# Rank-32 mixing products of two row groups, interleaved pass by pass

### Which function is being tuned?

```python
xxx = xa + sx * maa_x
t = jnp.tanh(xxx @ maa_w1).reshape(B, L, 5, -1)      # five times rank 32
m = jnp.einsum('blfd,fdc->blfc', t, maa_w2)          # the rank-32 products
mw, mk, mv, mr, mg = (m[:, :, j] for j in range(5))
xw = xa + sx * (maa_w + mw)
xk = xa + sx * (maa_k + mk)
xv = xa + sx * (maa_v + mv)
xr = xa + sx * (maa_r + mr)
xg = xa + sx * (maa_g + mg)
...
k = (xk @ Wk.T).reshape(B, L, H, S)
v = (xv @ Wv.T).reshape(B, L, H, S)
r = (xr @ Wr.T).reshape(B, L, H, S)
g = jax.nn.silu(xg @ Wg.T)
w = time_decay + jnp.tanh(xw @ decay_w1) @ decay_w2
```

### What was edited?

The passes of two values of j are issued in turns: keys with values, then receptance with gate, then decay alone as before. For each column block both banks are claimed first, and then each of the three passes is issued for one j and for the other. The order of banks, of VectorE's evictions and of the counts that GpSimd waits for follows. On VectorE the low parts of the first group's weights come two by two behind each pair of rows in place of one behind each, and the low part of the mixed keys, which came after the receptance, comes after the gate; those of values and receptance come after the decay.

```diff
--- before.py
+++ after.py
@@ -57,6 +57,8 @@
 TILES = GROUPS * CT
 ALL_UNITS = GROUPS * UNITS
 MIX_ORDER = [1, 2, 3, 4, 0]
+MIX_PAIRS = [(1, 2), (3, 4), (0,)]
+MIX_TURNS = [(j, ct) for pair in MIX_PAIRS for ct in range(CT) for j in pair]
 LN_EPS, RMS_EPS = 1e-5, 1e-6
 MASKED = 3.0e38
 MEM_AT = 16512
@@ -383,7 +385,7 @@
         rec_stored = sig("rec_stored")
 
         readers = {"rank4": (mix_rank, 1), "rank1": (mix_rank, 2)}
-        readers |= {("mix", j, ct): (mix_scaled, n * CT + ct + 1) for n, j in enumerate(MIX_ORDER) for ct in range(CT)}
+        readers |= {("mix", j, ct): (mix_scaled, n + 1) for n, (j, ct) in enumerate(MIX_TURNS)}
         readers |= {("k", ct): (k_ready, ct + 1) for ct in range(CT)} | {("v", ct): (v_ready, ct + 1) for ct in range(CT)}
         readers |= {"dec1": (dec_rank, 1)} | {("r", ct): (r_ready, ct + 1) for ct in range(CT)}
         readers |= {("dec2", ct): (dec_exp, ct + 1) for ct in range(CT)} | {("g", ct): (g_ready, ct + 1) for ct in range(CT)}
@@ -792,14 +794,19 @@
                 if first:
                     pe.wait_ge(mix2_lo.sem, mix2_lo.per)
                 pe.wait_ge(mix_t_lo.sem, mix_t_lo.at(g))
-                for j in MIX_ORDER:
-                    rows_j = slice(MIXR * (j % 4), MIXR * (j % 4) + MIXR)
-                    w, t = (mix2a_s, mix_t4_s) if j < 4 else (mix2b_s, mix_t1_s)
+                for pair in MIX_PAIRS:
                     for ct in range(CT):
-                        ps = ra.claim(pe, g, ("mix", j, ct))
                         cols = slice(ct * P, (ct + 1) * P)
-                        ra.filled(exact(ps[:, 0:GT], (w[0][rows_j, cols], w[1][rows_j, cols]), (t[0][rows_j, :], t[1][rows_j, :]), True, True),
-                                  ("mix", j, ct))
+                        for j in pair:
+                            ra.claim(pe, g, ("mix", j, ct))
+
+                        for a, b in ((0, 0), (1, 0), (0, 1)):
+                            for j in pair:
+                                rows_j = slice(MIXR * (j % 4), MIXR * (j % 4) + MIXR)
+                                w, t = (mix2a_s, mix_t4_s) if j < 4 else (mix2b_s, mix_t1_s)
+                                last = mm(ra.bank(("mix", j, ct))[:, 0:GT], w[a][rows_j, cols], t[b][rows_j, :], start=a + b == 0, stop=b == 1)
+                                if b == 1:
+                                    ra.filled(last, ("mix", j, ct))
                 for n, name in enumerate("kvrg"):
                     if first:
                         pe.wait_ge(kvrg_lo.sem, n + 1)
@@ -1569,7 +1576,7 @@
 
             with pool.Fori(0, GROUPS) as g:
                 for n in range(MIX):
-                    pool.wait_ge(mix_scaled.sem, mix_scaled.at(g, (n + 1) * CT))
+                    pool.wait_ge(mix_scaled.sem, mix_scaled.at(g, MIX_TURNS.index((MIX_ORDER[n], CT - 1)) + 1))
                     m = (mixed_s[n][2] if n < MIX - 1 else mixed_w).rearrange("p c (b l) -> p c b l", b=GB)
                     tt(m, m, ext[:, :, :, 1:LEN + 1], ALU.add).then_inc(mixed_ready.sem, 1)
 
@@ -1694,21 +1701,26 @@
                 for n, t in enumerate((mix_t4_s, mix_t1_s)):
                     dve.wait_ge(mix_t_hi.sem, mix_t_hi.at(g, n + 1))
                     v.tensor_tensor(t[1], t[2], t[0].bitcast(F32), ALU.subtract).then_inc(mix_t_lo.sem, 1)
-                for n, j in enumerate(MIX_ORDER):
-                    dst = mixed_s[n][2] if n < MIX - 1 else mixed_w
-                    if n == MIX - 1:
+                for m, pair in enumerate(MIX_PAIRS):
+                    if m == 2:
 
                         dve.wait_ge(w_ready.sem, w_ready.at(g, 0))
                     for ct in range(CT):
-                        ps = ra.take(dve, g, ("mix", j, ct))
-                        v.scalar_tensor_tensor(dst[:, ct, :], ps[:, 0:GT], vcol(VECS[5 + j], ct), shift[:, ct, :],
-                                               ALU.add, ALU.mult).then_inc(mix_scaled.sem, 1)
-                    if first and n < MIX - 1:
-                        w = w_kvrg_s[n]
-                        dve.wait_ge(kvrg_hi.sem, n + 1)
-                        v.tensor_tensor(w[1], w[2], w[0].bitcast(F32), ALU.subtract).then_inc(kvrg_lo.sem, 1)
-                    if n >= 2:
-                        low_mixed(g, n - 2)
+                        for j in pair:
+                            n = MIX_ORDER.index(j)
+                            dst = mixed_s[n][2] if n < MIX - 1 else mixed_w
+                            ps = ra.take(dve, g, ("mix", j, ct))
+                            v.scalar_tensor_tensor(dst[:, ct, :], ps[:, 0:GT], vcol(VECS[5 + j], ct), shift[:, ct, :],
+                                                   ALU.add, ALU.mult).then_inc(mix_scaled.sem, 1)
+                    if first and m < 2:
+                        for n in (2 * m, 2 * m + 1):
+                            w = w_kvrg_s[n]
+                            dve.wait_ge(kvrg_hi.sem, n + 1)
+                            v.tensor_tensor(w[1], w[2], w[0].bitcast(F32), ALU.subtract).then_inc(kvrg_lo.sem, 1)
+                    if m == 1:
+                        low_mixed(g, 0)
+                low_mixed(g, 1)
+                low_mixed(g, 2)
                 low_mixed(g, 3)
                 if not last_group:
                     centre_1(g + 1)
```

### Where does the old version spend its time?

How to read it: one execution, slowest core, us unless ns; L and a number is a source line. 1 busy time by engine, 2 the same in 40 slices (tenths; PEclk the granted TensorE clock), 3 DMA queues, 4 the chain that set the end, 5 groups by cost and what they waited for, 6 DMA issues and landing times.

```text
span 1777.6 us, 25989 instructions
## 1 busy us (share of the span) xinstructions
PE 1578.1 (89%) x10096; PEld 1263.9 (71%) x10096; DVE 1040.6 (59%) x1788; ACT 706.9 (40%) x1486; POOL 507.3 (29%) x243
## 2 busy tenths in 40 slices
PE   4799999589888989889898879999999879999998
PEld 2678788467566656567777776676766658898998
DVE  3625545389878989656556536887788534222221
ACT  3343442323222333324424336878777523121211
POOL 0504314298767878600000011101000001111111
PEclk7697898889999999889998889999999889999999
DMA  4021210899998988611211215445334520202010
GB/s 165 19 93 38 74 64 28 255 269 277 282 279 265 272 266 268 199 60 54 93 56 38 82 52 170 123 120 119 101 104 108 215 79 1 74 1 74 0 37 19
DMA packets 133472, 217.53 MB, mean 122 GB/s; under 512 B 27120, under 2 KB 97392, under 8 KB 133360
## 3 DMA queue, kind: packets, MB, share of 16 engines
q1 hardware_dynamic: 113408, 162.88, 29.0%
q10 hardware_dynamic: 19952, 53.11, 10.5%
HBM read 159.08 MB, written 56.89 MB: 121 GB/s over the span
## 4 chain that ended last, share of the span: by engine, by line
PE 67%; DMA 12%; DVE 8%; issue 6%; ACT 4%; POOL 2%; SPq 0%; ACTq 0%; DVEq 0%; POOLq 0%
PE ps_all L759 17%; PE ps_all L761 15%; PE ps_all L760 15%; DMA ctx_raw<-ctxT 6%; PE ps_all L1070 3%; PE ps_all L1059 3%; DMA k_mid<-k_out 3%; PE ps_all L1145 3%; PE ps_all L1086 2%; DVE masked_s L1903 2%; PE ps_all L846 1%; PE ps_all L790 1%; DMA lat_raw<-x_mid 1%; DMA res_in<-x_mid 1%; POOL mixed_raw L1574 1%
## 5 line engine op out<-in xcount | busy, mean ns | idle before, releaser
L1617 POOL TENSOR_TENSOR ring<-ring,rec_in 128x1600 f32<-128x1600 f32 x64 | 232.1, 3628 | 73.0 <-DVE ring L1754 73.0
L1754 DVE TENSOR_TENSOR_SCAN ring<-rec_in,ps_all 128x400 f32<-128x400 f32 x256 | 238.7, 974 | 8.5
L1475 ACT ACTIVATE probs<-masked_s,row_min 100x472 f32<-100x472 f32 x256 | 174.3, 682 | 59.8 <-DVE row_min L1903 58.6
L1903 DVE CUSTOM_DVE_ANT_0 masked_s<-ps_all,mask_r 100x472 f32<-100x472 f32 x256 | 155.4, 645 | 61.4 <-PE ps_all L1059 61.4
L1744 DVE TENSOR_TENSOR ps_all<-ps_all,values 128x792 f32<-128x792 f32 x128 | 124.6, 973 | 70.6 <-ACT ps_all L1293 65.9
L1653 POOL TENSOR_TENSOR hid_hi<-hid,one 128x400 fp32r<-128x400 f32 x64 | 54.7, 854 | 354.1 <-ACT hid L1544 354.1
L1971 DVE TENSOR_TENSOR hid_lo<-hid,hid_hi 128x400 fp32r<-128x400 f32 x64 | 36.8, 575 | 200.2 <-POOL hid_hi L1653 200.2
L1544 ACT ACTIVATE hid<-ps_all,vec 128x400 f32<-128x400 f32 x64 | 38.1, 596 | 258.0 <-PE ps_all L761 258.0
L1574 POOL TENSOR_TENSOR mixed_raw<-mixed_raw,ext 128x1600 f32<-128x1600 f32 x16 | 67.7, 4264 | 205.9 <-DVE mixed_raw L1704 205.9
L1070 PE MATMUL ps_all<-heads_sb,probs 100*124 100x100 f32 x1024 | 111.8, 252 | 8.2 <-ACT pT L1481 5.8
L759 PE MATMUL ps_all<-ctx_hi,w_ck_hi 128*128 128x364 f32 x256 | 92.3, 360 | 29.7 <-ACT k_out L1324 22.5
(11 more groups left out here) (279 smaller groups left out, 3992.2 us busy)
## 6 DMA issues: line engine op xcount, KB each, us to landing
values<-rec_mid ACTq DMA_DIRECT2D x126, 400.0 KB, 7.0
rec_mid<-rec_out SPq DMA_DIRECT2D x16, 800.0 KB, 3.6
rec_in<-rec_mid SPq DMA_DIRECT2D x16, 800.0 KB, 7.9
v_mid<-v_out SPq DMA_DIRECT2D x48, 248.0 KB
val_sb<-v_mid SPq DMA_DIRECT2D x16, 744.0 KB
k_mid<-k_out SPq DMA_DIRECT2D x64, 182.0 KB, 8.0
key_sb<-k_mid SPq DMA_DIRECT2D x16, 728.0 KB, 5.6
ctx_raw<-ctxT SPq DMA_DIRECT2D x16, 722.0 KB, 16.3
```

Of the source, the lines that this page charges most:

```text
L1475: af(probs[M % 2 * 4 + a][0:LEN, 0:KEYS], masked_s[a][0:LEN, :], ACT.Exp, bias=row_min[0:LEN, M % 2, a:a + 1], scale=-1.0, accum_out=row_s ...
L1617: tt(ring[U % RING], ring[U % RING], spread(rec_in[T % CT][:, 2, :], 1, 4), ALU.mult).then_inc(weighed.sem, 1)
L1754: last = v.tensor_tensor_scan(ring[U % RING][:, i, :], w, bank[i][:, 0:GT], 0.0, ALU.mult, ALU.add)
L1903: v.tensor_tensor_reduce(masked_s[a][0:LEN, :], bank[a][0:LEN, 0:KEYS], mask_r[s % 2][0:LEN, :], 1.0, MASKED, ALU.add, ALU.min, accum_out= ...
```

### What were the times without the change?

| | |
|---|---|
| time, median of 3 runs | 1777.49 us (1775.96 to 1783.83) |
| profiled execution: its time, its span | 1779.4 us, 1777.6 us |
| mean granted clock of TensorE | 0.928 |
| TensorE busy | 1578.1 us, 89% |
| VectorE busy | 1040.6 us, 59% |
| ScalarE busy | 706.9 us, 40% |
| GpSimd busy | 507.3 us, 29% |
| rank-32 passes, from j = 0 to 3, first of three (64 of them) | mean 526 ns, 30.8 us in all |
| VectorE evictions of j = 1 to 4 (64 of them) | mean 628 ns, 37.3 us in all |

### What did the forecast say?

The prediction took TensorE and, close behind, VectorE to bound the kernel where the change acts. Three groups at 1.2 to 2.4 us net each give some 5.5 us, the first group zero: 1772 us, range 1763 to 1779.

### What happened to the run time?

New time over old: 0.9958, so close to no change.

The changed kernel takes 1772.62 us (median of 20 runs, 1765.53 to 1779.92) against 1778.57 us (20 runs, 1773.89 to 1787.9) of the kernel before. The medians lie 5.9 us apart. The ratio is 0.9958, with a 95% interval of 0.9942 to 0.9974, which is 7.5 us less, between 4.6 and 10.3. The profiled execution has a span of 1768.5 us.

The account below looks back on a forecast made before the run.

Parts of the forecast that it names:

- A pair of blocks costs one, as blocks on different rows overlap already where receptance meets gate: Mixing products on TensorE: for 16 of 20 column blocks, a pair costs about 1.0 us in place of 2.0 us.
- VectorE then bounds the pairs, at 0.56 us an eviction: Second group's mixing: VectorE cannot follow TensorE, needing 1.13 us for a pair; sixteen evictions end near 140.1 us.
- a slower GpSimd: Before the key projection: with late banks, a reason to take 2 to 2.5 us earlier instead of about 3 us.
- the low part at 2.7 us: VectorE, second group: the first low part of the mixed rows follows the sixteen evictions and ends near 143 us.
- The keys start 2 to 2.5 us earlier, 1.2 to 2.4 us of it kept, 5.5 us in three groups: Key projection after the mixing: earlier start, partly lost at the lower clock; three groups give some 5.5 us.
- the discount for an earlier start at half clock: Time passed at TensorE's lower clock: an earlier start buys half unless the clock rises earlier too; 1.2 to 2.4 us net.
- The first group counts as zero: First group: keys start later behind all four low weights, but the 3.43 us stall inside them vanishes; net zero.
- The strongest way to a slower kernel: First group's keys delayed the full 4 us, clock low during pair passes so other groups win nothing: 1782 us.

### Why was the prediction right?

The prediction was 1772 us with a range of 1763 to 1779, 5.5 us less than before, and most likely within half a per cent. Measured were 1772.62 us and a ratio of 0.9958 (0.9942 to 0.9974), 7.5 us less. The main cause is that TensorE runs rank-32 passes of two row groups at the same time, once VectorE's low parts no longer stand between the evictions that free its banks: with both, the four mixing stretches of the groups, up to the first value projection, took 122.0 us in sum in place of 128.2 (means of two profiles each); with VectorE's order alone 125.5 us, with TensorE's order alone 127.4 us. Neither half gives the gain, and their savings, 2.7 and 0.8 us, add to 3.5 of 6.1 us. In the three later groups alone the halves save 2.4 and 2.7 us and both together 7.2 us. That is read from the stretches; the timed runs cannot rank the halves, at ratios of 0.9977 and 0.9975 with intervals of some 0.18% to each side. The number came out close partly by luck: the forecast for the three later groups was 1.7 us too small, and the loss in the first, 1.1 us, was not in it.

- *A pair of blocks costs one, as blocks on different rows overlap already where receptance meets gate.* Right. The kernel before started passes on the same rows 0.33 us apart and on different rows 0.16 us apart there; in the changed one two passes share each step of 0.33 us at the lower level of the clock. With whole blocks alternating in place of passes the four stretches were the same to 0.1 us in sum. The Trainium skill says in TensorE: Matmul & The Clock Gate, Part 3, that matmuls on distinct row groups run concurrently, each starting about 4 ns behind the one before it; the traces agree in kind, with the two starts of a pair 0.00 to 0.04 us apart. It says in the same part that matmuls never start out of program order; with alternating blocks the gate's first pass started 0.49 us before the receptance's second, which stands ahead of it in the program, so between row groups it did not hold here, and the measurement decides.
- *VectorE then bounds the pairs, at 0.56 us an eviction.* Right for the pairs: sixteen evictions in 8.76 us without a gap, and TensorE left waiting 0.90 us ahead of the keys in the second group. The low part behind them waited for more than VectorE: GpSimd's sum of the keys and ScalarE's high part ended at 141.69 us, 0.09 us after the last of these evictions. The forecast had only "a slower GpSimd" for this. It also put the low part at 2.7 us, and it took 3.36 us. The Trainium skill, TensorEngine Tiling (Array Packing), PSUM Bottleneck, warns that tiling speeds up TensorE and not the evacuation of PSUM, which may limit after a fourfold speed-up; this trace agrees, already with two row groups.
- *The keys start 2 to 2.5 us earlier, 1.2 to 2.4 us of it kept, 5.5 us in three groups.* The term was somewhat small. The keys started 2.5, 2.3 and 3.0 us earlier in groups two to four (13.2, 13.2 and 13.1 us behind the first pass, against means of 15.7, 15.5 and 16.1), and 7.2 us of these 7.8 were still there at the value projection. In sum the discount for an earlier start at half clock was too large, but not in each group: 2.5 of 2.5, 1.3 of 2.3 and 3.4 of 3.0 us were left. The mean granted clock from the first pass to the values was 0.68, 0.69 and 0.71, against 0.66, 0.70 and 0.67 and then 0.70, 0.70 and 0.63 in the two profiles of before. So the third group paid a discount like the one forecast, and the fourth paid none, though there the kernel before itself moved by 1.56 us from one profile to the other.
- *The first group counts as zero.* Mis-sized: it lost 1.1 us (44.8 us against 44.3 and 43.1 in the two profiles of before, so between 0.5 and 1.7). The stall inside the keys did vanish, as said. But the keys began 32.0 us behind the first pass, against 25.2 and 28.1 us. VectorE's low weights, 2.28 to 2.29 us each before, took 4.04 to 5.07 us, as GpSimd's sums of keys and values now start ahead of them; the last section has the rows. Making the low keys first in this group brought back 0.4 us only.
- *What the prediction did not see* is how much the new order on VectorE matters. It took it for granted and priced it in no term. With the old order of the low parts the four stretches are 5.4 us longer than the changed kernel's; the key projection waits 1.35 us for the last gate block's bank, and then 0.94 us for a decay block's, in the second group.

The strongest way to a slower kernel, keys delayed by 4 us in the first group and a clock so low that the others win nothing, was half there: the first group's keys came 3.9 to 6.8 us later, but only 1.1 us of that were left at the values. The other half did not come.

### What carries over to other kernels?

Where products have 32 rows of weights, place neighbouring blocks on different row groups; whole blocks in turn are enough, and the passes of one need not be woven into the other's. Then look at who empties the banks: a job of several evictions' length in the middle of VectorE's queue cost 0.4 to 0.9 us a group while TensorE went one block at a time, and 2.3 us in the second group once it went two at a time, so move it behind the last eviction whose bank is needed. Change the two together, as either alone shortened these stretches by under half of what both did. And look at what else the next stage needs: here the chain from GpSimd to ScalarE ends with the evictions, so it is next in line.

### What did the runs show that was not expected?

In the rows below VectorE's low parts and GpSimd's sums run one after the other, whole instruction by whole instruction, and the one that starts second waits. In the kernel before, VectorE's low part of the key weights starts 0.16 us ahead of GpSimd's sums and takes 2.28 us:

```profile
45.96 2.28 DVE L1709 TENSOR_TENSOR w_k_lo<-w_k_raw,w_k_hi 128x2048 fp32r<-128x2048 f32 x1
```

```profile
46.12 8.54 POOL L1574 TENSOR_TENSOR mixed_raw<-mixed_raw,ext 128x1600 f32<-128x1600 f32 x2 [45.67 <-DVE mixed_raw L1704]
```

ScalarE starts on GpSimd's first sum only at 51.44 us, 5.3 us after GpSimd's start. In the changed kernel's first group GpSimd is first. VectorE's timeline:

```profile
48.39 5.07 DVE L1719 TENSOR_TENSOR w_k_lo<-w_k_raw,w_k_hi 128x2048 fp32r<-128x2048 f32 x1
54.72 4.04 DVE L1719 TENSOR_TENSOR w_v_lo<-w_v_raw,w_v_hi 128x2048 fp32r<-128x2048 f32 x1 [1.25 <-ACT w_v_hi L1248]
...
73.30 1.81 DVE L1698 TENSOR_TENSOR mixed_lo<-mixed_raw,mixed_hi 128x1600 fp32r<-128x1600 f32 x1
```

and GpSimd's, and ScalarE's, which starts when GpSimd's first sum is there:

```profile
48.02 8.59 POOL L1581 TENSOR_TENSOR mixed_raw<-mixed_raw,ext 128x1600 f32<-128x1600 f32 x2 [47.56 <-DVE mixed_raw L1713]
```

```profile
51.35 1.54 ACT L1251 ACTIVATE mixed_hi<-mixed_raw 128x1600 fp32r<-128x1600 f32 x1 [7.07 <-POOL mixed_raw L1581]
```

GpSimd starts at 48.02 us and has its first sum by 51.35; VectorE's low part of the key weights, issued at 48.39, ends at 53.46, 2.1 us behind that, which is its undisturbed length (2.28 us before). GpSimd's second sum then lasts until 56.61, some 3.2 us after VectorE is done. So the 5.07 us are a wait and a normal run. In TensorE's timeline of this group the third pair of receptance and gate blocks waits 10.00 us for banks, and the keys start after 9.32 us of idle time:

```profile
59.45 0.67 PE L807 MATMUL ps_all<-mix_t_hi,mix2a_hi 32*128 32x400 f32 x1 [10.00 <-DVE mixed_raw L1713]
...
75.21 0.67 PE L761 MATMUL ps_all<-mixed_hi,w_k_hi 128*128 128x400 f32 x1 [9.32 <-issue]
```

The low part of the mixed keys takes 1.81 us in the first group, when GpSimd is idle, and 3.36 us in the second, when it is not: those 1.5 us are more than the 0.90 us that TensorE waits there. The sixteen evictions, which read one operand from PSUM, ran at 0.55 us each beside GpSimd's first sum. The Trainium skill, SBUF — State Buffer, Who interferes with whom, says that an instruction of VectorE with two inputs in SBUF contends with a GpSimd instruction that reads SBUF, and its Summary: rules for kernel authors that the second to issue blocks until the first finishes; the traces agree, with the durations above. That moving the GpSimd sums would bring the keys forward was not tried.
